# Cross-attention, one core: one program instead of two, keys and values from split rows in rings

### What does this kernel compute?

```python
q = split_heads(x @ w_q, 20)
k, v = split_heads(text @ w_k, 20), split_heads(text @ w_v, 20)
out_text = merge(softmax(q @ k.T / sqrt(32)) @ v)
k_ip, v_ip = split_heads(ip_h @ w_k_ip, 20), split_heads(ip_h @ w_v_ip, 20)
out_ip = merge(softmax(q @ k_ip.T / sqrt(32) + mask_ip) @ v_ip)
out = (out_text + out_ip) @ w_out + b_out + x
```

### Which lines change?

The two programs become one. ctx and the key and value weights of the text tokens come in rows of 128 through a ring of 8 buffers (`raw`), are split into high and low `F32R` parts (ctx by ScalarE and GpSimd, weights by ScalarE and VectorE, the weight parts in a ring of 5), and keys and values are made in three passes, as the queries are. The image tokens' matmuls stay plain, in pieces of 128 columns. x of the first tile and the query weights are loaded and split in between; the output weights are split before the loop, as the keys lie in their place until they are stored. The keys of the first batch are copied from SBUF to SBUF. The value fills of the text tokens go by row of weights now, four batches to each, with half the columns at a time. The units' loop is unchanged but for its waits. The diff, cut to what acts on the order of work:

```diff
+HALF = D // 2
+RAWS, WRING = 8, 5
...
+        ctx_hi = sb("ctx_hi", [P, CK, B * TEXT], F32R, temp)
+        ctx_lo = sb("ctx_lo", [P, CK, B * TEXT], F32R, temp)
+        w_hi = sb("w_hi", [P, WRING, D], F32R, temp)
+        w_lo = sb("w_lo", [P, WRING, D], F32R, temp)
+        ctx_ip = sb("ctx_ip", [P, CK, B * IP], F32, temp)
+        raw = sb("raw", [P, RAWS, D], F32, temp)
...
+    kt_hi = wo_hi[:, :, :].rearrange("p k n -> p (k n)")[:, 0:G * B * KEYS].rearrange("p (g b n) -> p g b n", g=G, b=B)
+    kt_lo = wo_lo[:, :, :].rearrange("p k n -> p (k n)")[:, 0:G * B * KEYS].rearrange("p (g b n) -> p g b n", g=G, b=B)
...
+    RAW = [(kind, k) for k in range(CK) for kind in ("ctx", "wk")]
+    RAW += [("wv", 0), ("wv", 1), *(("wkip", k) for k in range(CK)), ("wv", 2), ("wv", 3), *(("wq", k) for k in range(G)),
+            *(("wv", k) for k in range(4, CK)), *(("wvip", k) for k in range(CK)), *(("wo", k) for k in range(G))]
+    RAW_FREED = {"ctx": ctx_lo_done, "wk": w_lo_done, "wv": w_lo_done, "wkip": k_ip_mm, "wvip": v_ip_mm,
+                 "wq": wq_lo_done, "wo": wo_lo_done}
...
+            def load_raw(n):
+                kind, k = RAW[n]
+                if n >= RAWS:
+                    freed, at = RAW[n - RAWS]
+                    sp.wait_ge(RAW_FREED[freed], at + 1 + (CK if freed == "wv" else 0))
+                place = raw[:, n % RAWS, :]
+                if kind == "wv":
+                    rows, cols = slice(k % 4 * 2 * P, (k % 4 + 1) * 2 * P), slice(k // 4 * HALF, (k // 4 + 1) * HALF)
+                    sp.dma_start(place.rearrange("p (k n) -> p k n", k=2),
+                                 wv[rows, cols].rearrange("(k p) n -> p k n", p=P)).then_inc(raw_loaded[n % RAWS], 16)
+                else:
+                    rows = sources[kind][k * P:(k + 1) * P, :]
+                    sp.dma_start(place[:, 0:rows.shape[1]], rows).then_inc(raw_loaded[n % RAWS], 16)
...
+            def keep_keys():
+                sp.wait_ge(kt_hi_done, G + 1)
+                sp.dma_start(keys[:, 0, :, :].bitcast(F32), kt_hi[:, :, 0, :].bitcast(F32)).then_inc(first_keys, 16)
+                sp.dma_start(keys_d[:, 0], kt_hi.bitcast(F32)).then_inc(kt_stored, 16)
+                sp.wait_ge(kt_lo_done, 2 * G)
+                sp.dma_start(keys[:, 1, :, :].bitcast(F32), kt_lo[:, :, 0, :].bitcast(F32)).then_inc(first_keys, 16)
+                sp.dma_start(keys_d[:, 1], kt_lo.bitcast(F32)).then_inc(kt_stored, 16)
+            def keep_values():
+                for b in range(B):
+                    sp.wait_ge(v_read, B + b + 1)
+                    sp.dma_start(v_d[0:TEXT, b, :], v_sb[:, b, :]).then_inc(v_stored, 16)
+                sp.wait_ge(v_ip_copied, 2)
+                for g in range(G):
+                    rows, cols = slice(g % J * B * IP, (g % J + 1) * B * IP), slice(g // J * P, (g // J + 1) * P)
+                    sp.dma_start(v_d[TEXT:, :, g * P:(g + 1) * P].rearrange("n b d -> (n b) d"),
+                                 v_ip[rows, cols]).then_inc(v_stored, 16)
+                sp.wait_ge(v_stored, 16 * (B + G))
...
-            for c in range(2):
-                load_x(c)
-            for g in range(G):
-                load_keys(0, g)
-            for c in range(2, G):
-                load_x(c)
+            for n in range(len(RAW)):
+                load_raw(n)
+                if RAW[n] == ("wk", 1):
+                    load_small()
+                elif RAW[n] == ("wkip", CK - 1):
+                    for c in range(G):
+                        load_x(c)
...
+            def make_keys(k):
+                pe.wait_ge(ctx_hi_done, k + 1)
+                pe.wait_ge(ctx_lo_done, k + 1)
+                pe.wait_ge(w_hi_done, k + 1)
+                pe.wait_ge(w_lo_done, k + 1)
+                n = w_place(k)
+                for g in range(G):
+                    cols = slice(g * P, (g + 1) * P)
+                    out = k_bank[g][:, 0:B * TEXT]
+                    nc.tensor.matmul(out, w_hi[:, n, cols], ctx_lo[:, k, :], start=k == 0, stop=False)
+                    nc.tensor.matmul(out, w_lo[:, n, cols], ctx_hi[:, k, :], start=False, stop=False)
+                    last = nc.tensor.matmul(out, w_hi[:, n, cols], ctx_hi[:, k, :], start=False, stop=k == CK - 1)
+                last.then_inc(w_used, 1)
...
+            def make_values(v):
+                n, half = w_place(CK + v), v // 4
+                pe.wait_ge(w_hi_done, CK + v + 1)
+                pe.wait_ge(w_lo_done, CK + v + 1)
+                for two in range(2):
+                    k, cols = v % 4 * 2 + two, slice(two * HALF, (two + 1) * HALF)
+                    for b in range(B):
+                        text = slice(b * TEXT, (b + 1) * TEXT)
+                        out = v_bank[half * B + b][0:TEXT, 0:HALF]
+                        nc.tensor.matmul(out, ctx_lo[:, k, text], w_hi[:, n, cols], start=k == 0, stop=False)
+                        nc.tensor.matmul(out, ctx_hi[:, k, text], w_lo[:, n, cols], start=False, stop=False)
+                        last = nc.tensor.matmul(out, ctx_hi[:, k, text], w_hi[:, n, cols], start=False, stop=k == CK - 1)
+                        if k == CK - 1 and b < B - 1:
+                            last.then_inc(v_mm, 1)
+                last.then_inc(w_used, 1)
...
+            def prepare():
+                for k in range(CK):
+                    make_keys(k)
+                pe.wait_ge(small_loaded, 6 * 16)
+                for k in range(CK):
+                    make_ip("wkip", k, k_ip_bank, k_ip_mm)
+                pe.wait_ge(kt_hi_done, 3)
+                pe.wait_ge(kt_lo_done, 3)
+                make_values(0)
+                turn_ip()
+                for v in range(1, 4):
+                    make_values(v)
+                pe.wait_ge(kt_hi_done, G + 1)
+                pe.wait_ge(kt_lo_done, 2 * G)
+                for v in range(4, CK):
+                    make_values(v)
+                pe.wait_ge(v_read, 2)
+                for k in range(CK):
+                    make_ip("wvip", k, v_ip_bank, v_ip_mm)
+                pe.wait_ge(v_read, 2 * B)
+                pe.wait_ge(wq_hi_done, G)
+                pe.wait_ge(wq_lo_done, G)
...
+                if u == 0:
+                    pe.wait_ge(v_ip_copied, 2)
+                if t < TPB:
+                    pe.wait_ge(first_keys, 2 * 16)
+                else:
+                    pe.wait_ge(keys_loaded[g], 16 * (t // TPB))
...
+                if p == 0:
+                    pe.wait_ge(wo_hi_done, G)
+                    pe.wait_ge(wo_lo_done, G)
...
+            def w_high(kind, k):
+                n = k + (CK if kind == "wv" else 0)
+                wait_raw(act, kind, k)
+                wait(act, w_used, n - WRING + 1)
+                nc.scalar.activation(w_hi[:, w_place(n), :], raw_place(kind, k), ACT.Copy).then_inc(w_hi_done, 1)
...
+            def prepare():
+                nc.scalar.preload_act_table_set("natural_log_exp_and_others")
+                for k in range(CK):
+                    ctx_high(k)
+                    w_high("wk", k)
+                w_high("wv", 0)
+                w_high("wv", 1)
+                for c in range(G):
+                    split_x(c)
+                for g in range(G):
+                    kt_high(g)
+                act.wait_ge(k_ip_mm, CK)
+                copy_ip(k_ip, k_ip_bank, k_ip_copied)
+                w_high("wv", 2)
+                act.wait_ge(k_ip_turned, 1)
+                nc.scalar.activation(kt_hi[:, :, :, TEXT:],
+                                     turn_bank[:, 0:G * B * IP].rearrange("p (g n b) -> p g b n", g=G, b=B),
+                                     ACT.Copy, scale=SCALE).then_inc(kt_hi_done, 1)
+                w_high("wv", 3)
+                for k in range(G):
+                    wait_raw(act, "wq", k)
+                    nc.scalar.activation(wq_hi[:, k, :], raw_place("wq", k), ACT.Copy).then_inc(wq_hi_done, 1)
+                w_high("wv", 4)
+                for n in range(B):
+                    read_values(n)
+                for v in range(5, CK):
+                    w_high("wv", v)
+                for n in range(B, 2 * B):
+                    read_values(n)
+                act.wait_ge(v_ip_mm, CK)
+                copy_ip(v_ip, v_ip_bank, v_ip_copied)
+                act.wait_ge(kt_stored, 2 * 16)
+                act.wait_ge(first_keys, 2 * 16)
+                for k in range(G):
+                    wait_raw(act, "wo", k)
+                    nc.scalar.activation(wo_hi[:, k, :], raw_place("wo", k), ACT.Copy).then_inc(wo_hi_done, 1)
...
-            for c in range(G):
-                split_x(c)
+            prepare()
...
+            def prepare():
+                for k in range(CK):
+                    w_low("wk", k)
+                    if k == 1:
+                        mask_columns()
+                    if k >= 2:
+                        for n in range((k - 2) * 3, min((k - 1) * 3, B * BOXES)):
```

(209 more changed lines are left out.)

177 lines of the change are left out of this document (4 added, 173 removed).

### What did one profiled run look like?

One profiled execution on the slowest core, in us unless ns is written; L12 is line 12 of the kernel. 1 busy time (PEld: TensorE's weight loads), 2 busy tenths in 40 slices (PEclk: granted clock), 3 DMA queues, 4 the chain that ended last, 5 costly groups with the idle time before them and its releaser, 6 DMA issues.

```text
span 925.3 us, 24886 instructions
## 1 busy us (share of the span) xinstructions
PE 876.3 (95%) x9075; PEld 654.2 (71%) x9075; DVE 642.5 (69%) x1029; ACT 607.0 (66%) x2902; POOL 442.3 (48%) x404
## 2 busy tenths in 40 slices
PE   8995677799999999999999999999999999999987
PEld 3563455577777777777777777777777777777755
DVE  0701266678778878787787877877877788878751
ACT  0212367676877777768777777687786877777730
POOL 0001255455646556465565564655655646555330
PEclk9998678799999999999999999999999999999989
DMA  9736435567877778777777778777787868776683
GB/s 333 264 124 215 114 90 125 129 161 189 211 185 205 199 198 197 212 183 196 190 197 211 188 182 222 182 198 193 194 222 188 208 172 206 188 193 160 164 202 117
DMA packets 80533, 173.59 MB, mean 188 GB/s; under 512 B 15740, under 2 KB 21052, under 8 KB 80156
## 3 DMA queue, kind: packets, MB, share of 16 engines
q1 hardware_dynamic: 80412, 172.01, 70.0%
HBM read 63.16 MB, written 24.90 MB: 95 GB/s over the span
## 4 chain that ended last, share of the span: by engine, by line
PE 76%; ACT 5%; SPq 3%; DMA 3%; DVE 2%; issue 1%; POOL 0%; DVEq 0%; ACTq 0%
PE s_bank L490 13%; PE q_bank L471 11%; PE q_bank L472 9%; PE q_bank L473 9%; PE o_bank L518 8%; PE o_bank L520 8%; PE o_bank L519 8%; PE pv_bank L506 8%; ACT probs L580 4%; SPq L420 3%; DMA by_key<-blocks 2%; DMA x_raw<-xT 1%; DVE top L626 1%; ACT q_hi L572 0%; PE s_bank L527 0%
## 5 line engine op out<-in xcount | busy, mean ns | idle before, releaser
L580 ACT ACTIVATE probs<-s_bank,top 128x120 f32<-128x120 f32 x1280 | 445.7, 401 | 175.7 <-DVE ip_s L628 175.7
L580 ACT ACTIVATION_READ_ACCUMULATOR probs<-s_bank,top 128x1 f32 x1280 | 317.3, 248 | 0.0
L716 POOL TENSOR_TENSOR probs<-probs,shares 128x960 f32<-128x960 f32 x160 | 283.4, 1792 | 0.0
L722 POOL TENSOR_TENSOR x_lo<-x_raw,x_hi 128x512 fp32r<-128x512 f32 x80 | 101.9, 1282 | 362.0 <-ACT x_hi L567 361.9
L652 DVE STREAM_TRANSPOSE blocks<-probs 128x1024 f32<-128x1024 f32 x160 | 197.6, 1236 | 6.9 <-POOL probs L716 6.9
L626 DVE TENSOR_REDUCE top<-s_bank 128x8 f32<-128x960 f32 x160 | 184.3, 1152 | 14.4 <-PE s_bank L490 7.9
L471 PE MATMUL q_bank<-x_lo,wq_hi 128*128 128x512 f32 x400 | 172.8, 432 | 13.2 <-POOL x_lo L722 13.2
L472 PE MATMUL q_bank<-x_hi,wq_lo 128*128 128x512 f32 x400 | 162.7, 407 | 0.0
L473 PE MATMUL q_bank<-x_hi,wq_hi 128*128 128x512 f32 x400 | 162.6, 406 | 0.0
L518 PE MATMUL o_bank<-att_lo,wo_hi 128*128 128x512 f32 x375 | 149.3, 398 | 1.0 <-DVE out_sb L671 1.0
L490 PE MATMUL s_bank<-keys,q_hi 32*128 32x128 f32 x2560 | 130.2, 283 | 19.8 <-ACT probs L580 18.4
(11 more groups left out here) (68 smaller groups left out, 890.9 us busy)
## 6 DMA issues: line engine op xcount, KB each, us to landing
by_key<-blocks SPq DMA_DIRECT2D x640, 128.0 KB, 2.4
x_raw<-xT SPq DMA_DIRECT2D x81, 256.0 KB, 3.2
residual<-xT SPq DMA_DIRECT2D x75, 256.0 KB, 3.6
outT<-out_sb SPq DMA_DIRECT2D x75, 256.0 KB, 3.4
w_a<-wk SPq DMA_DIRECT2D x8, 320.0 KB, 5.7
w_c<-wv SPq DMA_DIRECT2D x1, 2560.0 KB, 13.3
w_b<-wkip SPq DMA_DIRECT2D x1, 2560.0 KB, 19.5
w_a<-wvip SPq DMA_DIRECT2D x1, 2560.0 KB, 9.3
```

The costliest lines, as they stand in the source:

```text
L580: last = nc.scalar.activation(probs[:, u % 2, j, rt, 0:TEXT], s_bank[:, j, at:at + TEXT], ACT.Exp, bias=top[:, u % 2, j, rt:rt + 1], accum ...
L716: nc.gpsimd.tensor_tensor(part, part, shares[:, slot, 0, 8 * half:8 * half + 8].unsqueeze(2).to_broadcast([P, 8, TEXT]), ALU.mult).then_in ...
```

### How fast was the old version?

| | us |
|---|---|
| median of 3 runs (lowest to highest) | 922.67 (921.8 to 925.27) |
| the profiled execution's own time | 927.31 |
| its span in the profile | 925.3 |
| TensorE busy, matmuls | 876.3 (95%) |
| VectorE, ScalarE, GpSimd busy | 642.5, 607.0, 442.3 |
| mean granted TensorE clock | 0.968 of full |

### What was expected?

Bound: TensorE's way to the first score at 101.40 us. Preparation 37 + 9 + 31 + 5 = 82 us, then projection, high and low parts and output weights' split: score 12 us earlier, 922.7 - 12 = 911 us, range 902 to 920.

### Did it help?

New time over old: 0.9932, so faster.

| | before | after |
|---|---|---|
| median us (lowest to highest) | 922.67 (921.8 to 925.27) | 915.50 (914.68 to 919.32) |
| ratio, with its 95% interval | | 0.9932 (0.9913 to 0.9952) |
| span in the profile | 925.3 | 916.4 |
| start of TensorE's first score | 101.40 | 94.89 |
| TensorE's last matmul of keys and values ends | 79.84 | 87.03 |

What follows compares the result with a forecast made beforehand.

Steps and rivals of the forecast that it cites:

- The time moves as the start of the first score: Loop behind the first score: both kernels run the same one, so time moves by as much as that score moves.
- About 18 us between the last value fill and the last chunk's projection go away: Gap ahead of the first score: x is loaded and split while TensorE works, removing about 18 us.
- A pause behind the keys, 5 us with its lower clock: TensorE behind the keys: evictions wait on ScalarE's five x chunks until 44.5 us, wanted at 41; 5 us with lower clock.
- The first load of x was put at 28 us: Loads during the preparation: three rounds of x loads from about 28 us, ending at 42.
- Keys from 7 to 37 us: Text keys on TensorE: 120 split matmuls of 480 columns, about 0.22 us each at full clock, 26 us; first few 0.43.
- Values 31 us, image passes 9 us: Values: 192 split products of 320 columns, 28 to 38 us, say 31; image passes about 9 us from column counts.
- Some microseconds for the output weights' split: Ahead of the first score: some microseconds for the output weights' split that ScalarE does ahead.
- The sum said 82 us for the end of the preparation: Preparation's end on TensorE: keys to 37, image passes 9, values 31 and pause 5 give 82 us.
- 12 us: First score expected at about 89 to 90 us instead of 101.40, 12 us earlier, with the time falling as much.
- The way to slower, a lower clock throughout: Whole preparation: small waits for split rows keep the clock low, first score near 130 us, about 950 us; slower 0.08.

### Why was the prediction right in its size, and what carried the gain?

The main cause of the 7.2 us is the three-pass products, not the earlier x: with one plain matmul in place of the three passes the changed kernel took 923.13 us, and the whole gain was gone. With the first x loaded and split behind the preparation again it took 916.26 us, and nearly all of the gain stayed. Four kernels side by side (start of TensorE's first score, time, both us):

| | plain products | three passes |
|---|---|---|
| x behind the preparation (all work ahead of the first projection) | 101.40, 922.67 (before) | 94.42, 916.26 |
| x during the preparation | 101.10, 923.13 | 94.89, 915.50 (after) |

Three passes bring 6.4 and 7.6 us of time in the two rows, x in its new place 0.8 us and nothing in the two columns, which is within the spread of the runs. The table is not a clean one: the kernel before is two programs, so its place also holds what the merging, the ring of buffers and the splits cost or save. The new program with plain products and late x was not run.

With plain products the keys ended at 40.50 us and with three passes at 39.85, so their saving there was eaten by a stop of 3.0 us and the lower clock behind it. What arrived was 6.4 us on the values.

- *The time moves as the start of the first score.* Right, to a few microseconds. Median time less first score is 821.3 us before, 820.6 after, and 821.0 to 822.6 in five of the six variants. The sixth, with x, the mask work and the output weights all moved, has 817.3. But this takes a start in one execution from the median of several. Within the profiled executions, span less first score is 823.9 us before, 821.5 after and 817.1 to 821.7 in the variants, with 817.7 for that sixth. The loop does not start alike in all of them: the second score follows the first by 11.9 us before and after, by 10.3 with the output weights moved alone and by 9.15 with all three. How much of the scatter comes from that is not shown.
- *About 18 us between the last value fill and the last chunk's projection go away.* They went: from the end of the preparation to the first score it was 21.6 us before and 7.9 after. But the net gain did not come from there, as early x put a chain of loads ahead of the key evictions (the copies of the finished keys out of the matmul banks) on ScalarE. With x put back behind the preparation the pause and the lower clock behind it were gone, and the preparation ended 12.9 us earlier (74.11 against 87.03, 1.8 of them from a shorter stop inside the keys). From there to the first score it took 12.4 us longer, so that the first score hardly moved (0.5 us).
- *A pause behind the keys, 5 us with its lower clock.* The mechanism was right, and this is the term of the sum most mis-sized: 8.74 us of standing still, then 5 us at a granted clock of 0.50, in which 19 matmuls took 0.267 us each in place of 0.147, 2.3 us more. That makes 11 us in place of 5. The first load of x was put at 28 us and issued at 35.8, because the last load ahead of it waited for a buffer that VectorE frees. With x issued at about 20.5 us, nothing else moved but the order of its splits, the pause vanished and the kernel took 906.93 us.
- *Keys from 7 to 37 us.* They took 6.1 to 39.85. The size of a pass was right (0.215 us for 480 columns). The stop of 3.0 us was not foreseen: VectorE's mask instructions, put between the splits of the key rows, delayed the fourth row's low part. TensorE came out of that stop at a granted clock of 0.50 and ran 14 to 15 matmuls at 0.40 us. With the mask work taken out of that loop the keys ended at 33.9 us and the time was 908.55 us.
- *Values 31 us, image passes 9 us.* 31.1 and 7.4. The 31.1 agrees by luck: it holds the 2.3 us of lower clock that the prediction had put into the pause, and the same work took 28.8 us where there was no pause before it. At full clock a pass of 320 columns took 0.147 us, about as its columns go (480 took 0.215), so the weight loads added next to nothing. The Trainium skill, "FP8 and Floating Point Precision", section "TensorE Precision Notes", says that true FP32 takes 4 passes through the array; the trace agrees roughly: 0.80 us a plain product of 480 columns at full clock (two records of 0.40), 3.7 times one pass of 0.215.
- *Some microseconds for the output weights' split.* Right: the stop ahead of the first score was 4.17 us, and 1.41 us with these weights loaded and split earlier (912.51 us).

The sum said 82 us for the end of the preparation and it was 87.0: the keys ended 2.9 us late, pause and lower clock took 6 us more than said, and the image passes and the values at full clock gave back 3.8. From there to the first score it was 7.9 us, as forecast. So 12 us became 6.5, and the time fell by 7.2. The way to slower, a lower clock throughout, did not come: the granted clock was down only for 5 to 6 us behind each of two stops. The first 9 matmuls also took 0.40 us each, though the clock recorded there is 1.00.

### What carries over to other kernels?

Loads moved into a busy stage cost what stands behind them in the engines' queues, which are worked off in order: follow each engine's queue from the moved instruction to the next one that the bottleneck engine waits for, and each ring slot to the engine that frees it. Here a chain of transfers and splits of 14 us, put right ahead of the evictions, gave back all that it had saved; started ten loads earlier it made no pause, and the kernel was 8.6 us faster. Take away each of the two parts of a change by itself, and if you can both at once: the part that was expected to pay need not be the one that does.

### What did the runs show of the hardware?

Some small VectorE instructions took as long as the rest of the GpSimd instruction beside them. After the change, VectorE's timeline:

```profile
14.12 0.22 DVE L663 TENSOR_SCALAR test_y<-grid_y,box 128x16 f32<-128x16 f32 x1
14.37 1.10 DVE L664 TENSOR_TENSOR inside<-test_y 128x16 f32<-128x16 f32 x1
...
15.98 1.10 DVE L664 TENSOR_TENSOR inside<-test_y 128x16 f32<-128x16 f32 x1
...
18.76 1.79 DVE L677 TENSOR_TENSOR w_lo<-raw,w_hi 128x640 fp32r<-128x640 f32 x1
...
20.93 0.19 DVE L664 TENSOR_TENSOR inside<-test_y 128x16 f32<-128x16 f32 x1
```

and GpSimd's:

```profile
12.69 2.73 POOL L832 TENSOR_TENSOR ctx_lo<-raw,ctx_hi 128x480 fp32r<-128x480 f32 x2 [0.30 <-ACT ctx_hi L521]
15.76 1.27 POOL L832 TENSOR_TENSOR ctx_lo<-raw,ctx_hi 128x480 fp32r<-128x480 f32 x1 [0.33 <-ACT ctx_hi L521]
...
18.68 1.19 POOL L832 TENSOR_TENSOR ctx_lo<-raw,ctx_hi 128x480 fp32r<-128x480 f32 x1 [0.20 <-ACT ctx_hi L521]
```

The product of two masks of 16 columns took 0.19 us with GpSimd idle (from 20.93 us); beside GpSimd it took 1.10 and ended at 15.47 and 17.08 us, within 0.06 us of the end of the GpSimd instruction beside it (15.42, 17.03). Two `TENSOR_SCALAR` of 16 columns took 1.20 and 1.19 us there (from 13.01 and 17.31 us), in place of 0.29 and 0.23. The mask work of three boxes took 5.7 us in place of 2.1. The fourth key row's low part was ready at 20.55 us, against 14.93 with the mask work moved behind the keys, so these 3.6 us are most of its delay. The Trainium skill, "SBUF — State Buffer", section "SBUF: two separate sides", describes this as a port pair held by whichever of the two engines starts first, a VectorE instruction with two SBUF inputs among them, for the whole instruction; the trace agrees for VectorE waiting on GpSimd. An estimate from these numbers: without the 3.6 us the low part would have been ready near 17 us, ahead of 17.7, when TensorE wanted it, and the stop would not have come. No run separates this wait from the mask work itself, so its share of the 3.0 us is argued, not shown.
